# A graph network and a routed expert layer on one core: w2's low part, the one-hots of the histogram and the order of the scatters are changed

## The chip, the cores and the metric

The program runs on one core of one Trainium2 chip. The metric is its device time in microseconds. An execution's own time is slightly longer than the span of its trace, which runs from the first to the last recorded instruction.

## The reference, cut to what matters

```python
# x (6250, 256), dst (100000,) sorted node numbers, node_vec (6250,)
deg  = zeros(6250).at[dst].add(1.0);  c = deg / 6249
f    = [c, c*noise*0.1 + c, 1/(c + 1e-8), sqrt(c)]          # four features per node
feats = concat(f_i[:, None] * W_i[None, :] + b_i)            # (6250, 256)
x1   = x + relu(feats @ W1 + b1) @ W2 + b2
u    = layernorm(x1);  xn = layernorm(u) * gamma + beta
logits = xn @ Wr + br                                        # 8 experts, best 2, softmax over the two
y    = sum_e weight_e * (gelu(xn @ w1[e] + b1[e]) @ w2[e] + b2[e])   # 256 -> 512 -> 256
out  = x1 + y
```

All inputs and outputs are float32. Each node takes part in two of the eight experts.

## The kernel before, in words

The five engines run queues written out by hand; each engine goes through its own list in order and waits on semaphores. There is no planner.

**Histogram.** The 100000 destinations lie as 125 rows of 800. A destination is split into a high part (98 values) and a low part (64). For a chunk of 16 columns VectorE compares the two parts with running numbers and writes two bfloat16 one-hot tiles, `oh_hi` of 1568 and `oh_lo` of 1024 elements a row (function `onehots`, L690 and L693). TensorE then multiplies, for each of the 16 columns, the 98 columns of the high one-hot (stationary) with the 64 of the low one (moving) and adds all of it into `bank[0]` (function `count`, L1012). The tiles are laid out in quads: four neighbouring columns of destinations are innermost, so a stationary operand is read with a step of four elements. There are 50 chunks and four buffers; VectorE may be four chunks ahead.

**Weights.** float32 products are made from a high part (rounded to the form that TensorE takes) and a low part (the rest). For w2, SyncE loads one expert at a time into two staging buffers (L299, L336), ScalarE rounds it to `w2h` (L547) and GpSimd subtracts to give `w2l` (L444); a staging buffer is loaded again when its subtraction is done. w1 is kept raw (`w1r`, L295) and split when an expert is used (L605, L903).

**Splits of mix and bias.** TensorE multiplies the feature weights into a 5 x 256 matrix `mix`, ScalarE copies it out of PSUM (L553), and GpSimd splits it into three bfloat16 parts (L475 to L479); before that it splits the second bias b2 in the same way (L465 to L468) and places its parts with three DMAs (L470). GpSimd does this behind the eight subtractions and behind its constants (`ident`, `ones`, `below`, `three` and running numbers, L446 to L461). SyncE then places `mix` with six DMAs (L341).

**Features.** When all chunks are counted, VectorE computes the four features (L710 to L723), splits them into three bfloat16 parts (L726 to L730) and SyncE stores them to DRAM (L343) and loads them back in another layout (L328). TensorE multiplies them with `mix_rows` (L1043), then with the second layer (L1052, L1054), and VectorE adds x (L861).

**Routing.** The nodes go through in seven groups of seven tiles of 128 rows. When a group is routed (`dest_ready`), GpSimd scatters its tiles with indirect DMAs, two for each tile (function `scatter`, L494), to a region per expert in DRAM. The first five groups are scattered one after the other. Of the sixth group the first `BETWEEN = 3` tiles follow; the other four tiles and the seven of the last group are taken one at a time, one behind each of the first eleven outputs.

**Experts.** 56 slots of 256 rows. Each is loaded (L370), turned (L1108), multiplied with w1 (L1121 to L1123, 24 multiplications) and w2 (L1137 to L1139, 24), biased by VectorE (L942), weighted by ScalarE (L624) and added to the output in DRAM by two indirect DMAs of GpSimd (function `send_y`, L505 and L521). There are two output buffers, and a send waits for the landing of the one before.

## Time and profile before

| | |
|---|---|
| median of 3 runs | 635.57 us (633.71 to 637.18) |
| profiled execution, own time | 632.87 us |
| its span | 630.8 us |
| busy time: TensorE, VectorE, ScalarE, GpSimd | 541.7, 494.0, 357.9, 371.6 us |
| histogram on VectorE | 8.74 to 104.43 us |
| first features multiplied | 118.72 us |
| first expert multiplication (L1121) | 239.05 us |

Times in the rows are microseconds from the start of the span, in order start, duration, engine, line and operation. The bracket at the end of a row is the engine's idle time before it and what ended it. "x4" behind a row means that so many instructions stand merged in it. A time that stands for a mean of pipelined matrix multiplications isn't their spacing; the spacing follows from the merged row of a run of them.

### The profile page before, as it was taken

To read this page: it belongs to the slowest core of one execution; us is meant where nothing else is said; L and a number is where in the kernel's file an instruction comes from. 1 tells how busy PE (TensorE), PEld (TensorE's weight loads), DVE (VectorE), ACT (ScalarE), POOL (GpSimd) and SP (SyncE) were. 2 spreads that over 40 slices of the span, in tenths; PEclk is the share of its full clock that TensorE was granted. 3 is DMA by queue.
4 is the path that set the end of the run, shared out by engine and by line. 5 is a ranking of instruction groups with operands and counts; after the bars stand their busy time and mean duration, and the time that the engine had idled before them with its cause. 6 is when DMAs were issued, how large, how long until landed. Compare 5 with 4: busy or idle time off the path is not lost.

```text
span 630.8 us, 15715 instructions
## 1 busy us (share of the span) xinstructions
PE 541.7 (86%) x4415; PEld 510.5 (81%) x4416; DVE 494.0 (78%) x1200; ACT 357.9 (57%) x791; POOL 371.6 (59%) x325
## 2 busy tenths in 40 slices
PE   3995787499999768798989898999999999999960
PEld 3984686277777658798979898999999999999960
DVE  5999998167778778877878887888888887888830
ACT  0212300055555636677766786877787777777730
POOL 2577671001777777488886655565565566565654
PEclk9999999999999857899999999999999999999995
DMA  7643100822587455456665454545454454545442
GB/s 270 163 119 98 36 1 1 249 99 71 176 247 217 167 166 199 118 132 141 123 119 90 73 94 68 96 71 95 72 89 78 71 96 85 82 84 83 72 46 33
DMA packets 58792, 69.27 MB, mean 110 GB/s; under 512 B 13075, under 2 KB 45020, under 8 KB 58637
## 3 DMA queue, kind: packets, MB, share of 16 engines
q0 software_dynamic: 21344, 27.65, 24.6%
q1 hardware_dynamic: 37420, 41.31, 23.5%
q8 instruction: 10, 0.16, 0.1%
q14 instruction: 18, 0.14, 0.1%
HBM read 32.05 MB, written 36.87 MB: 109 GB/s over the span
## 4 chain that ended last, share of the span: by engine, by line
PE 38%; DVE 18%; issue 14%; DMA 12%; POOL 10%; DVEq 2%; ACT 2%; POOLq 1%; ACTq 1%; SPq 0%
DMA out_dram<-arena,y_row 11%; PE bank L1012 8%; POOL out_dram L521 7%; PE bank L1054 4%; PE bank L1121 4%; PE bank L1122 4%; PE bank L1123 4%; DVE arena L693 3%; PE bank L1138 2%; PE bank L1139 2%; PE bank L1137 2%; POOL routed L494 2%; PE bank L1072 2%; PE bank L1108 2%; DVE arena L690 2%
## 5 line engine op out<-in xcount | busy, mean ns | idle before, releaser
L521 POOL DMA_INDIRECT out_dram<-arena,y_row x112 | 194.2, 1734 | 34.9 <-issue 33.7
L494 POOL DMA_INDIRECT routed<-arena,dest x98 | 99.1, 1012 | 87.9 <-DVE dest L794 58.4
L611 ACT ACTIVATE hbuf<-bank,b1cur 128x256 f32<-128x256 f32 x224 | 99.7, 472 | 86.8 <-PE bank L1123 86.8
L1121 PE MATMUL bank<-xth,w1cur 128*128 128x256 f32 x448 | 131.4, 293 | 19.6 <-DVE xtl L912 19.5
L1137 PE MATMUL bank<-w2h,hth 128*128 x448 | 130.2, 291 | 0.0
L1123 PE MATMUL bank<-xth,w1cur 128*128 128x256 f32 x448 | 128.4, 287 | 0.0
L1122 PE MATMUL bank<-xtl,w1cur 128*128 128x256 f32 x448 | 128.3, 286 | 0.0
L1138 PE MATMUL bank<-w2l,hth 128*128 x448 | 125.9, 281 | 0.0
L1139 PE MATMUL bank<-w2h,htl 128*128 x448 | 125.8, 281 | 0.0
L1121 PEld LDWEIGHTS bank<-xth,w1cur 128*128 128x128 f32 x448 | 87.2, 195 | 25.3 <-issue 20.4
L1012 PE MATMUL bank<-arena 125*98 125x64 bf16 x800 | 77.6, 280 | 21.3 <-DVE arena L693 21.3
L1012 PEld LDWEIGHTS bank<-arena 125*98 125x98 bf16 x800 | 75.5, 188 | 23.4 <-DVE arena L693 22.9
L1122 PEld LDWEIGHTS bank<-xtl,w1cur 128*128 128x128 f32 x448 | 87.5, 195 | 0.0
L1123 PEld LDWEIGHTS bank<-xth,w1cur 128*128 128x128 f32 x448 | 87.5, 195 | 0.0
L1138 PEld LDWEIGHTS bank<-w2l,hth 128*128 128x128 f32 x448 | 84.6, 189 | 0.0
L1137 PEld LDWEIGHTS bank<-w2h,hth 128*128 128x128 f32 x448 | 84.5, 189 | 0.0
L1139 PEld LDWEIGHTS bank<-w2h,htl 128*128 128x128 f32 x448 | 84.3, 188 | 0.0
L923 DVE TENSOR_TENSOR htl<-hbuf,hth 128x512 fp32r<-128x512 f32 x112 | 77.3, 690 | 2.8 <-ACT hth L619 0.8
L505 POOL TENSOR_TENSOR fence<-fence 128x1 f32<-128x1 f32 x56 | 17.3, 309 | 95.2 <-DMA out_dram<-arena,y_row 73.3
L903 DVE TENSOR_TENSOR w1cur<-w1r,w1cur 128x1024 fp32r<-128x1024 f32 x56 | 68.8, 1228 | 0.0
L605 ACT CAST w1cur<-w1r 128x1024 fp32r x56 | 58.4, 1044 | 3.1 <-issue 3.1
L690 DVE TENSOR_TENSOR arena<-arena 125x1568 bf16<-125x1568 bf16 x50 | 58.3, 1165 | 0.2 <-PE bank L1012 0.2
(178 smaller groups left out, 917.4 us busy)
## 6 DMA issues: line engine op xcount, KB each, us to landing
xg<-routed SPq DMA_DIRECT2D x56, 259.0 KB, 2.9
arena<-in_x_dram SPq DMA_DIRECT2D x6, 896.0 KB, 6.7
w1r<-in_L_ffn_W_dram SPq DMA_DIRECT2D x2, 2048.0 KB, 12.8
hbuf<-in_L_ffn_W_dram SPq DMA_DIRECT2D x8, 512.0 KB, 3.9
out_dram<-arena SPq DMA_DIRECT2D x7, 512.0 KB, 3.6
routed<-pad_rows SPq DMA_DIRECT2D x9, 259.0 KB, 3.9
out_dram<-arena SPq DMA_DIRECT2D x6, 384.0 KB, 2.6
out_dram<-arena,y_row POOLq DMA_INDIRECT x112, 4.1
```

The costliest lines, as they stand in the source:

```text
L494: pool.indirect_dma_start(out=routed[:, :], out_offset=bass.IndirectOffsetOnAxis(dest[0:rows, g % RINGS, k, j:j + 1], 0), in_=ring[g % RIN ...
L521: pool.indirect_dma_start(out=out[:, :], out_offset=bass.IndirectOffsetOnAxis(y_row[:, q, h:h + 1], 0), in_=ybuf[:, q % 2, h, :], in_offse ...
L611: act.activation(hbuf[:, b, m, :], bank[2 + 2 * b + m // 2][:, (m % 2) * TILE:(m % 2 + 1) * TILE], ACT.Gelu, bias=b1cur[:, b, m:m + 1]).th ...
L690: dve.tensor_tensor(oh_hi[0:EP, b, :, :, :], dst_hi[0:EP, cols].rearrange("p (q t) -> p q t", t=QUAD).unsqueeze(2).to_broadcast([EP, quads ...
L923: dve.tensor_tensor(htl[:, b, m, :], hbuf[:, b, m, :], hth[:, b, m, :].bitcast(F32), ALU.subtract).then_inc(S["htl_ready"], 1)
L1012: mm = pe.matmul(bank[0][0:HI, 0:LO], oh_hi[0:EP, b, t // QUAD, :, t % QUAD], oh_lo[0:EP, b, t // QUAD, :, t % QUAD], start=False, stop=False)
L1121: pe.matmul(o, w1cur[:, b, 0, cols], xth[:, b, k, :], start=(k == 0), stop=False)
L1122: pe.matmul(o, w1cur[:, b, 0, cols], xtl[:, b, k, :], start=False, stop=False)
L1123: mm = pe.matmul(o, w1cur[:, b, 1, cols], xth[:, b, k, :], start=False, stop=(k == KD - 1))
L1137: pe.matmul(o, hth[:, b, k, tok], high, start=(k == 0), stop=False)
L1138: pe.matmul(o, hth[:, b, k, tok], low, start=False, stop=False)
L1139: mm = pe.matmul(o, htl[:, b, k, tok], high, start=False, stop=(k == KH - 1))
```

## The change

Four edits are made together.

1. **w2.** One DMA loads all of w2 into the place of `w2l`, ScalarE rounds from there to `w2h`, and VectorE, behind the split of the features, subtracts in place, expert by expert. The staging buffers go. TensorE waits for all eight before the first expert. The loads of w1 move behind this one; the small loads come first.
2. **Splits of mix and bias.** They move from GpSimd to VectorE, behind the last one-hot and ahead of the features. GpSimd keeps the constants and the three placing DMAs. The bias is loaded by SyncE. The semaphore `prep_done` goes; those that waited for it wait for `consts` or `bias_moved`.
3. **One-hots.** The tiles are contiguous by destination column. Destinations are stored twice side by side (`PAIR = 2`), so the innermost run is two elements. The stationary operand is 128 columns: the 98 of this column and the 30 behind them, which fall in rows 98 to 127 of `bank[0]` that nothing reads. 30 zeros stand behind each tile.
4. **Scatters.** `BETWEEN = 7`: the whole sixth group is scattered ahead of output 0, and the last group's tiles behind the outputs 0 to 6.

```diff
-QUAD = 4
+PAIR = 2
-BETWEEN = 3
+BETWEEN = 7
...
-        oh_hi = hist(4 * HI * OH_TILES // 2).bitcast(BF16).rearrange("p (b q j t) -> p b q j t", b=4, j=HI, t=QUAD)
+        OH_HI = OH_TILES * HI + P - HI
+        oh_hi = hist(4 * OH_HI // 2).bitcast(BF16).rearrange("p (b n) -> p b n", b=4)
...
-        dst_hi = hist(ECOLS // 2).bitcast(BF16)
+        dst_hi = hist(ECOLS).bitcast(BF16).rearrange("p (c u) -> p c u", u=PAIR)
...
@@ SyncE, behind load_x(0)
-            with sp.Fori(1, E // 2) as i:
-                for b in range(2):
-                    sp.wait_ge(S["w2_low"], 2 * i + b - 1)
-                    sp.dma_start(stage[b]...
+            sp.dma_start(w2l[:, :].bitcast(F32).rearrange("p (e k d) -> p e k d", e=E, k=KH),
+                         w2.rearrange("e (k p) d -> p e k d", p=P)).then_inc(S["w2_in"], 16)
+            for k in range(KD):
+                sp.dma_start(w1r[:, :]...
...
@@ GpSimd
-            with pool.Fori(0, E // 2) as i:
-                for b in range(2):
-                    e = 2 * i + b
-                    pool.wait_ge(S["w2_high"], e + 1)
-                    at = bass.ds(e * EW, EW)
-                    pool.tensor_tensor(w2l[:, at], stage[b], w2h[:, at].bitcast(F32), ALU.subtract).then_inc(S["w2_low"], 1)
...
+            pool.wait_ge(S["bias_split"], 1)
             for q in range(3):
                 pool.dma_start(b2g[32 * q:32 * q + 1, :], bias_p[:, q, :]).then_inc(S["bias_moved"], 16)
...
@@ ScalarE
+            act.wait_ge(S["w2_in"], 16)
+            for e in range(E):
+                act.copy(w2h[:, e * EW:(e + 1) * EW], w2l[:, e * EW:(e + 1) * EW].bitcast(F32)).then_inc(S["w2_high"], 1)
...
@@ VectorE
+            dve.tensor_copy(dst_hi[0:EP, :, :], hi_i[0:EP, :].unsqueeze(2).to_broadcast([EP, ECOLS, PAIR])).then_inc(S["dve_step"], 1)
...
+                hi, lo = [EP, OH_TILES, HI // PAIR, PAIR], [EP, OH_TILES, LO // PAIR, PAIR]
+                dve.tensor_tensor(oh_hi[0:EP, b, 0:OH_TILES * HI].rearrange("p (t j u) -> p t j u", t=OH_TILES, u=PAIR),
+                                  dst_hi[0:EP, cols, :].unsqueeze(2).to_broadcast(hi),
+                                  num_hi[0:EP, :, :].unsqueeze(1).to_broadcast(hi), ALU.is_equal)
...
@@ VectorE, behind the last one-hot
+            dve.wait_ge(S["mix_copied"], 2)
+            dve.wait_ge(S["gnn_in"], 16 * GNN_LOADS)
+            dve.wait_ge(S["bias_in"], 16)
+            dve.tensor_tensor(mix, mix, mix_bias, ALU.add)
+            dve.tensor_tensor(br_bc[:], br_bc[:], br_raw[:], ALU.add)
+            then(dve.tensor_copy(bias_p[:, 0, :], bias_f))
+            dve.tensor_copy(mix_parts[:, 0, :], mix)
+            then(dve.tensor_tensor(bias_f, bias_f, bias_p[:, 0, :], ALU.subtract))
+            dve.tensor_tensor(mix, mix, mix_parts[:, 0, :], ALU.subtract)
+            then(dve.tensor_copy(bias_p[:, 1, :], bias_f))
+            dve.tensor_copy(mix_parts[:, 1, :], mix)
+            then(dve.tensor_tensor(bias_f, bias_f, bias_p[:, 1, :], ALU.subtract))
+            dve.tensor_copy(bias_p[:, 2, :], bias_f).then_inc(S["bias_split"], 1)
+            then(dve.tensor_tensor(mix, mix, mix_parts[:, 1, :], ALU.subtract))
+            dve.tensor_copy(mix_parts[:, 2, :], mix).then_inc(S["mix_split"], 1)
...
-            dve.wait_ge(S["prep_done"], 1)
+            dve.wait_ge(S["bias_moved"], 48)
...
+            for e in range(E):
+                dve.wait_ge(S["w2_high"], e + 1)
+                at = slice(e * EW, (e + 1) * EW)
+                dve.tensor_tensor(w2l[:, at], w2l[:, at].bitcast(F32), w2h[:, at].bitcast(F32), ALU.subtract).then_inc(S["w2_low"], 1)
...
@@ TensorE
-                    mm = pe.matmul(bank[0][0:HI, 0:LO], oh_hi[0:EP, b, t // QUAD, :, t % QUAD],
-                                   oh_lo[0:EP, b, t // QUAD, :, t % QUAD], start=False, stop=False)
+                    mm = pe.matmul(bank[0][:, 0:LO], oh_hi[0:EP, b, t * HI:t * HI + P],
+                                   oh_lo[0:EP, b, t, :], start=False, stop=False)
```

## Rows read from the trace of the kernel before

**Rows 1.** The head of the page.
```profile
span 630.8 us, 15715 instructions
```

**Rows 2.** Windows by stage: window, then busy us per engine, clock, DMA share, GB/s.
```profile
36.00:72.20 36.20, 24.42 (x245) 23.51 (x244) 35.99 (x27) 12.12 (x14) 25.26 (x8) 1.00 0.29 87
...
257.00:357.00 100.00, 88.67 (x714) 86.63 (x715) 79.54 (x173) 69.58 (x153) 77.17 (x64) 0.98 0.57 114
357.00:600.00 243.00, 237.95 (x1981) 234.95 (x1980) 204.41 (x459) 189.56 (x420) 143.72 (x114) 1.00 0.49 82
```

**Rows 3.** Timeline, start of the histogram: start us, us, engine, line, operation.
```profile
7.55 0.58 DVE L680 CAST arena<-arena 125x800 bf16<-125x800 int32 x1
...
8.74 0.98 DVE L690 TENSOR_TENSOR arena<-arena 125x1568 bf16<-125x1568 bf16 x1
...
14.70 0.97 DVE L690 TENSOR_TENSOR arena<-arena 125x1568 bf16<-125x1568 bf16 x1
```

**Rows 4.** Timeline, within the histogram and its last one-hot.
```profile
47.41 5.81 POOL L444 TENSOR_TENSOR w2l<-hbuf,w2h 128x1024 f32 x2 [3.57 <-ACT w2h L547]
...
50.93 3.13 DVE L690 TENSOR_TENSOR arena<-arena 125x1568 bf16<-125x1568 bf16 x1
...
103.75 0.68 DVE L693 TENSOR_TENSOR arena<-arena 125x1024 bf16<-125x1024 bf16 x1
```

**Rows 5.** Timeline, bias and mix splits, then features to first residual addition.
```profile
85.80 1.50 POOL L470 DMA_DIRECT2D arena<-arena  x3 [0.30 <-POOL arena L468]
...
89.15 0.10 POOL L472 MEMSET fence<- 128x1 f32 x1 [1.85 <-DMA arena<-arena]
...
95.73 4.40 SPq L341 DMA_DIRECT2D arena<-arena  x6
...
106.28 0.23 DVE L710 TENSOR_SCALAR arena<-bank 98x64 f32<-98x64 f32 x1 [1.86 <-PE bank L1033]
...
109.57 0.49 DVE L727 TENSOR_TENSOR arena<-arena 98x320 f32<-98x320 f32 x1
...
110.98 0.33 DVE L730 CAST arena<-arena 98x320 bf16<-98x320 f32 x1
...
118.72 0.58 PE L1043 MATMUL bank<-arena 30*128 30x128 bf16 x4 [12.48 <-DMA arena<-feat_dram]
...
121.77 0.42 DVE L861 TENSOR_TENSOR arena<-arena,bank 128x256 f32<-128x256 f32 x1 [10.40 <-PE bank L1054]
```

**Rows 6.** Timeline at L824 and L827, and the instructions of L903 by source.
```profile
225.40 0.33 DVE L824 TENSOR_TENSOR arena<-slot_no,cum 128x160 f32<-128x160 f32 x1
...
226.00 0.32 DVE L827 TENSOR_TENSOR arena<-arena,jump 128x160 f32<-128x160 f32 x1
...
L903 DVE TENSOR_TENSOR w1cur<-w1r,w1cur x56: 1224/1225/1293, 235.1 to 597.9; 128x1024 fp32r<-128x1024 f32 x56
```

**Rows 7.** Timeline, TensorE in the histogram and in the places step.
```profile
86.11 4.66 PE L1012 MATMUL bank<-arena 125*98 125x64 bf16 x48 [0.44 <-DVE arena L693]
...
152.99 0.37 PE L1081 MATMUL bank<-both,ones 128*128 128x64 bf16 x7
```

**Rows 8.** The DMA issues of the page: KB each, us to landing.
```profile
hbuf<-in_L_ffn_W_dram SPq DMA_DIRECT2D x8, 512.0 KB, 3.9
```

**Rows 9.** Timeline of GpSimd around the outputs.
```profile
252.26 0.97 POOL L494 DMA_INDIRECT routed<-arena,dest  x1 [0.30 <-issue]
...
258.50 0.68 POOL L505 TENSOR_TENSOR fence<-fence 128x1 f32<-128x1 f32 x1 [5.27 <-ACT arena L624]
...
283.51 1.62 POOL L521 DMA_INDIRECT out_dram<-arena,y_row  x1 [0.16 <-issue]
...
290.89 1.62 POOL L521 DMA_INDIRECT out_dram<-arena,y_row  x1 [0.16 <-issue]
...
348.10 1.57 POOL L521 DMA_INDIRECT out_dram<-arena,y_row  x1 [0.48 <-issue]
...
352.57 1.57 POOL L521 DMA_INDIRECT out_dram<-arena,y_row  x1 [0.16 <-issue]
```

More of the change, by code:

```diff
@@ L34 @@
 GNN_LOADS = 15
-BETWEEN = 3
+BETWEEN = 7
 SIGNALS = """
-    dst_in small_in gnn_in zeroed numbers consts prep_done spare_sent bias_moved rows_zeroed
-    beta_bc_ready w1_in b1_in b2_in mix_ps mix_copied mix_split mix_placed wrg_ready
+    dst_in small_in gnn_in zeroed numbers consts spare_sent bias_in bias_split bias_moved rows_zeroed
+    beta_bc_ready w2_in w1_in b1_in b2_in mix_ps mix_copied mix_split mix_placed wrg_ready
     w2_high w2_low onehot onehot_used degree sqrt_in sqrt_out feats_ready feat_kept
@@ L135, in gnn_ffn_kernel @@
         weight = sb("weight", [P, 4, 2], F32)
-        stage = [hbuf[:, b, :, :].rearrange("p k n -> p (k n)") for b in range(2)]
         gb = sb("gb", [P, 2, KD], F32)
@@ L250, in gnn_ffn_kernel @@
         sent = [sem(f"s_sent{r}") for r in range(RINGS)]
-        stage_w2 = [sem(f"s_stage_w2_{b}") for b in range(2)]
         xg_in = [sem(f"s_xg_in{r}") for r in range(2)]
@@ L293, in _ @@
             sp.dma_start(gb[:, 1, :], beta.rearrange("(k p) -> p k", p=P)).then_inc(S["small_in"], 16)
-            for k in range(KD):
-                sp.dma_start(w1r[:, :].rearrange("p (e k h) -> p e k h", e=E, k=KD)[:, :, k, :],
-                             w1[:, k * P:(k + 1) * P, :].rearrange("e p h -> p e h")).then_inc(S["w1_in"], 16)
-            for b in range(2):
-                sp.dma_start(stage[b].rearrange("p (k d) -> p k d", k=KH), w2_dram[b]).then_inc(stage_w2[b], 16)
             sp.dma_start(wr_raw, wr.rearrange("(k p) e -> p k e", p=P)).then_inc(S["gnn_in"], 16)
@@ L332, in _ @@
             load_x(0)
[L333 to L337 removed]
+            sp.dma_start(w2l[:, :].bitcast(F32).rearrange("p (e k d) -> p e k d", e=E, k=KH),
+                         w2.rearrange("e (k p) d -> p e k d", p=P)).then_inc(S["w2_in"], 16)
+            for k in range(KD):
+                sp.dma_start(w1r[:, :].rearrange("p (e k h) -> p e k h", e=E, k=KD)[:, :, k, :],
+                             w1[:, k * P:(k + 1) * P, :].rearrange("e p h -> p e h")).then_inc(S["w1_in"], 16)
             sp.wait_ge(S["mix_split"], 1)
@@ L346, in _ @@
             sp.wait_ge(S["feat_kept"], 16)
-            sp.wait_ge(S["prep_done"], 1)
+            sp.wait_ge(S["bias_moved"], 48)
             load_features(0)
@@ L436, in _ @@
                 pool.tensor_copy(beta_bc[:, k, :], gb[:, 1, k:k + 1].to_broadcast([P, P])).then_inc(S["beta_bc_ready"], 1)
-            with pool.Fori(0, E // 2) as i:
-                for b in range(2):
-                    e = 2 * i + b
-                    pool.wait_ge(S["w2_high"], e + 1)
-                    at = bass.ds(e * EW, EW)
-                    pool.tensor_tensor(w2l[:, at], stage[b], w2h[:, at].bitcast(F32), ALU.subtract).then_inc(S["w2_low"], 1)
             then(pool.memset(ident[:], 0.0))
@@ L461, in _ @@
             then(pool.memset(b2g, 0.0))
[L463 to L468 removed]
+            pool.memset(fence[:], 0.0).then_inc(S["consts"], 1)
+            pool.wait_ge(S["consts"], 1)
+            pool.memset(fence[:], 0.0).then_inc(S["carried"], 1)
+            pool.wait_ge(S["bias_split"], 1)
             for q in range(3):
                 pool.dma_start(b2g[32 * q:32 * q + 1, :], bias_p[:, q, :]).then_inc(S["bias_moved"], 16)
[L471 to L486 removed]
             def scatter(g, first=0, end=GROUP):
@@ L542, in _ @@
         def _(act):
-            with act.Fori(0, E // 2) as i:
-                for b in range(2):
-                    act.wait_ge(stage_w2[b], 16 * i + 16)
-                    act.copy(w2h[:, bass.ds((2 * i + b) * EW, EW)], stage[b]).then_inc(S["w2_high"], 1)
+            act.wait_ge(S["w2_in"], 16)
+            for e in range(E):
+                act.copy(w2h[:, e * EW:(e + 1) * EW], w2l[:, e * EW:(e + 1) * EW].bitcast(F32)).then_inc(S["w2_high"], 1)
             act.wait_ge(S["small_in"], 32)
@@ L1005, in _ @@
             pe.wait_ge(S["zeroed"], 1)
+            pe.wait_ge(S["numbers"], 3)
             zero_b = zeros.bitcast(BF16)
-            pe.matmul(bank[0][0:HI, 0:LO], zero_b[0:EP, 0:HI], zero_b[0:EP, 0:LO], start=True, stop=False)
+            pe.matmul(bank[0][:, 0:LO], zero_b[0:EP, 0:P], zero_b[0:EP, 0:LO], start=True, stop=False)
             def count(c, b):
@@ L1032, in _ @@
                 count(c, c % 4)
-            pe.matmul(bank[0][0:HI, 0:LO], zero_b[0:EP, 0:HI], zero_b[0:EP, 0:LO], start=False, stop=True).then_inc(S["degree"], 1)
+            pe.matmul(bank[0][:, 0:LO], zero_b[0:EP, 0:P], zero_b[0:EP, 0:LO], start=False, stop=True).then_inc(S["degree"], 1)
             def hidden(t):
@@ L1083, in places @@
                 mm.then_inc(S["pos_ps"], 1)
-            pe.wait_ge(S["prep_done"], 1)
+            pe.wait_ge(S["consts"], 1)
+            pe.wait_ge(S["bias_moved"], 48)
             pe.wait_ge(S["mix_placed"], 6 * 16)
```

53 lines of the change are left out of this document (14 added, 39 removed).

## The prediction

> **What bounds the kernel now.** The profiled execution spans 630.8 us [rows 1] and its own time is 632.87 us, 2.1 us around the span. I read the windows by stage first, then the timeline of the first 123 us, then the waits of GpSimd around the first output. Three stages matter. (a) The histogram, 8.74 to 104.43 us: VectorE writes two one-hot tiles per chunk (L690, L693), TensorE multiplies them sixteen times (L1012). VectorE has no idle time there, while TensorE is busy 24.4 of 36.2 us in the middle of it [rows 2]: VectorE sets the end. A free chunk takes 1.49 us: the L690 of chunk 0 starts at 8.74 and that of chunk 4 at 14.70 [rows 3]. Fifty such chunks would take 74.5 us; the stage takes 103.75 + 0.68 - 8.74 = 95.7 [rows 3, 4], so 21.2 us are lost. They are lost under GpSimd's work: while it subtracts w2 (L444, 47.41 to 53.22), an L690 takes 3.13 us in place of 0.97 [rows 3, 4]. Eight subtractions hit VectorE about once each for 2.2 us, 17 us; the rest falls on the constants and the bias and mix splits. (b) From the last one-hot to the first features multiplied, 104.43 to 118.7 [rows 4, 5]: a chain VectorE, SyncE, DMA, TensorE, in which VectorE ends at 111.31 and then idles 10.40 us until 121.77 [rows 5]. (c) The experts: TensorE is busy 237.95 of 243 us from 357 on, but 88.67 of 100 us between 257 and 357 [rows 2], where GpSimd issues outputs and late scatters in turn.
>
> **The change, part by part.**
>
> *w2's low part leaves GpSimd.* The eight L444 and the splits of bias and mix no longer run beside the one-hots. What stays beside them are the constants and the beta copies, small GpSimd work that now runs in the first 16 us. I estimate 0.5 us for them (between 0 and 2.2 us, the most that one L444 costs a one-hot [rows 4]). The gain of the histogram is 21.2 - 0.5 = 20.7 us.
>
> *One-hots with pairs.* L690 and L693 keep their element counts (1568 and 1024) and their bfloat16 type; only the innermost run falls from four to two, and the edge's number is read again for each pair of a row. The nearest rows for re-reading one word: L824, which takes each slot number eight times in a row, needs 0.33 us for 160 elements, and L827, which does not, 0.32 [rows 6]. So I take no change. The other bound is that the pairs stop being taken two at a time: a 128x1024 float32 subtraction takes 1.225 us (L903 [rows 6]) where the bfloat16 L693 of 1024 elements takes 0.68 [rows 4], so L693 +0.54, L690 by its size +0.83, 1.37 us a chunk, 69 us in all. The layouts cost something ahead of the loop: the two casts now write 1600 elements. The present one takes 0.58 us for 800 [rows 3]; a doubled cast adds at most its own 0.58 and I take 0.4 each, +0.8 us (bounds 0 and 2).
> L824 re-reads a word at full rate [rows 6], but with one float32 operand only. The Trainium skill ("Vector Engine (DVE) Microarchitecture Reference", Measured stream behaviour on trn2) says that a port streams at full rate only while elements come in runs of at least two adjacent 4-byte words, and gives 1.73 against 1.054 ns a column for one stream that hops every element. The old quad is such a run, the new pair is one word. If re-reading a word counted as a hop, a chunk would by that rule take about 1.6 times as long, an estimate of 45 us over the stage; that is the rival below, and the trace so far speaks against it.
>
> *128 stationary columns.* TensorE needs 93 ns per multiplication now: 48 take 4.66 us, (4.66 - 0.28)/47 [rows 7]; sixteen make 1.49 us, as long as VectorE's chunk, so it must not get slower. The trace has the new shape, 128x128 bfloat16 stationary with 64 moving columns, in L1081: seven in 0.37 us [rows 7], about 30 ns each. So a chunk takes TensorE 0.5 to 0.7 us and the tail behind the last one-hot (104.43 to 106.28, 1.85 us [rows 4, 5]) falls to under 1 us. That gain is covered by the next item. Upper bound: the time goes with the columns, 128/98 of 93 ns = 122 ns, 1.95 us a chunk; a rival.
> The 30 ns of L1081 are what makes me expect this [rows 7]. The Trainium skill ("TensorE: Matmul & The Clock Gate", Weight-path perf modes) has a fast weight load only for 128 columns that are not float32, about twice as fast; by it alone the estimate would be some 50 ns, 0.8 us a chunk, and VectorE would still bound; rule and row agree on that, and the row decides the number.
>
> *Mix and bias splits on VectorE, behind the last one-hot.* Twelve operations in two interleaved chains: the additions and subtractions at 0.34 to 0.5 us, the casts at 0.2 to 0.33 (L727 0.49 and L730 0.33 at 320 elements [rows 5]; these have 256), five full-size additions and subtractions, six casts and the small one: 5 x 0.40 + 6 x 0.25 + 0.2 = 3.7 us (3.0 to 5.0). Queued behind them on VectorE is the whole feature chain. TensorE's tail lies beside them, so the features start 3.7 us after the last one-hot in place of 1.85: +1.85 us. Behind bias_split GpSimd issues three DMAs; before, issue to landing took 85.80 to 89.15, 3.35 us [rows 5]. bias_split comes at about +3.0, so bias_moved at +6.5, and VectorE asks for it at +3.7 + 2.9 = +6.6: I take 0.2 us of wait (0 to 1.5). SyncE issues the six mix rows, 4.40 us [rows 5], from +3.7 to +8.1, and features are ready at +8.9: just in time. Were it late, each 0.1 us would pass on.
>
> *w2's low part on VectorE in the gap.* Eight times 1.225 us (L903, same size and kind [rows 6]) is 9.8 us and the gap is 10.40 [rows 5]. It fits with 0.6 us to spare, and w2 is then long converted. Price 0; if the cover is missing, 0.5 to 2 us.
>
> *Loads.* The small loads come 9 us sooner, w2 and w1 later. A w2 load of 512 KB takes 3.9 us from issue to landing [rows 8]; eight of them 31 us. Even if SyncE came to it only at 36 us, w2 would be in by 67 and ScalarE's eight conversions, about 1 us each, done by 76, before 84 us when VectorE asks for the mix behind them. w1 is wanted at 230. Price 0.
>
> *Seven tiles of the sixth group ahead of output 0.* Up to 252.26 GpSimd scatters at 1.27 us each; it ends there and idles 5.27 us for output 0 [rows 9]. Eight more scatters are 10.2 us, so output 0 leaves at about 263.7 instead of 258.50: 5.2 us late. It has two buffers, so VectorE first feels it two slots later. In return the last four steps of those with a scatter in them (7.4 us each, 283.51 to 290.89 [rows 9]) lose it, and without one GpSimd can follow at 4.5 (348.10 to 352.57 [rows 9]), under TensorE's own 6.4 us a slot (1981 multiplications in 243 us [rows 2], 52 a slot). TensorE loses 11.3 us of 100 in this stretch, against 2.1 per 100 later [rows 2]: at most 9.2 us can be won, at most 5.2 lost. The first sends get later, the last ones sooner; I take -1 us.
>
> **Sum.** -20.7 + 0.8 + 1.85 + 0.2 + 0 - 1 = -18.85, say -18.8 us. The profiled execution's own 632.87 would become 614.1. The median of the runs shown is 635.57, 2.7 us above it; from that I forecast 616.8 us.
>
> **The rivals.**
> *The one-hots get slower (slower than before).* Place: L690 and L693. Every 0.1 us on a chunk costs 5 us; from +0.38 us a chunk the gain is gone. At the full price of 1.37 us a chunk, 617 + 69 = 686 us. For it: no row has two bfloat16 streams in pairs with a re-read word. Against it: L824 and L827, and unchanged element counts. Chance 0.07 for anything above +0.38.
> *TensorE takes the histogram over.* At 122 ns the fifty chunks take 97.6 us from about 11.3, to 109 instead of 105.9; the splits hide behind it, so about +3 - 1 = +2 us, 638. Only L1081's 30 ns speaks against it, strongly, though its tiles start aligned and the new ones lie 196 bytes apart. Chance 0.04.
> *The late output costs.* Output 0's 5.2 us pass on whole and nothing is won: 616.8 + 1 + 5.2 = 623; with the gap overrun by 2 us, 625. For it: the send of one output waits for the landing of the one before, so GpSimd has little room to catch up. Chance 0.15.
> *More is won at the sends.* Half of the 9.2 us: 613. Chance 0.08.
> *The forecast,* 612 to 622 us: 0.66.
>
> The change reaches what it claims in any case but the first two. Range: 609 to 627, which leaves out both slow rivals and little else. About 0.5% (3 us) is what a measurement here can tell from no change. Faster by more than that: 0.66 + 0.15 + 0.08 = 0.89, less 0.01 for several small costs at once, 0.88; the first rival slower 0.07 and the second 0.02 of its 0.04 make 0.09; within 0.5%: 0.03.
>
> **What would show it.** Right: fifty L690 (now on another line) of 0.97 us without one of 3 us, the last one-hot near 85 us, VectorE's eight subtractions ending before its first residual addition with idle time left, the first expert multiplication 17 to 18 us sooner, and TensorE's idle time between the first output and the twelfth not above 11 us. Wrong: a chunk period above 1.6 us, TensorE's one-hot multiplications without idle time between chunks, the mix splits above 5 us, or SyncE's feature store later than feats_ready.

## The result and the profile after

The changed kernel takes **616.88 us** (median of 4 runs, 616.18 to 619.18), the kernel before beside it 635.62 us (633.71 to 637.18): the ratio is 0.9713 with a 95% interval from 0.9676 to 0.9750. The forecast was 616.8. Timed twice more, beside the experiments, the same kernel gave 618.04 (ratio 0.9723 [0.9694, 0.9753]) and 617.79 (0.9710 [0.9668, 0.9752]), so 18 to 19 us are won. A few executions beside the experiments fell in a slower state of about 660 us, and the ratios leave them out.

The two profiled executions lie closer together. That of before took 632.87 us, 2.7 below its median; that of after took 616.51, only 0.4 below its own. Trace against trace the change is worth 16.4 us, and the steps below have to add up to that, not to 18.7.

The page of after: its head, and of its second part the granted clock of TensorE in 40 slices of the span, in tenths (it reads 1.00 up to the first clock record of a trace, see the last section):

```profile
span 614.5 us, 15635 instructions
...
PEclk9995555999999569899999999999999999999995
```

The timeline of after: start us, us, engine, line, operation, out<-in, count, [idle before <- releaser]. L656 and L659 are the one-hots (before L690 and L693), L999 their multiplications (L1012), L676 to L687 the splits, L716 the subtractions of w2, L847 the first residual addition (L861), L461 a scatter (L494), L488 a send (L521).

```profile
8.42 1.11 DVE L646 CAST arena<-arena 125x1600 bf16<-125x1600 int32 x1
9.45 1.07 DVE L647 CAST arena<-arena 125x1600 bf16<-125x1600 int32 x1
10.55 0.98 DVE L656 TENSOR_TENSOR arena<-arena 125x1568 bf16<-125x1568 bf16 x1
...
12.29 1.04 PE L999 MATMUL bank<-arena 125*128 125x64 bf16 x16 [8.81 <-DVE arena L659]
...
37.64 1.02 PE L1013 MATMUL bank<-arena 128*128 128x8 f32 x4
38.51 3.57 PE L999 MATMUL bank<-arena 125*128 125x64 bf16 x64
42.31 0.68 PE L999 MATMUL bank<-arena 125*128 125x64 bf16 x16 [0.22 <-DVE arena L659]
...
84.71 0.68 DVE L659 TENSOR_TENSOR arena<-arena 125x1024 bf16<-125x1024 bf16 x1
85.31 0.41 DVE L676 TENSOR_TENSOR arena<-arena,xg 5x256 f32<-5x256 f32 x1
...
85.45 1.03 PE L999 MATMUL bank<-arena 125*128 125x64 bf16 x16 [0.45 <-DVE arena L659]
...
86.29 0.24 PE L1020 MATMUL bank<-pad_rows 125*128 125x64 bf16 x1
...
88.59 1.77 POOL L453 DMA_DIRECT2D arena<-arena  x3 [72.49 <-DVE arena L685]
...
88.85 0.21 DVE L691 TENSOR_SCALAR arena<-bank 98x64 f32<-98x64 f32 x1
...
92.11 0.33 DVE L707 CAST arena<-arena 98x320 bf16<-98x320 f32 x1 [0.39 <-DMA arena<-arena]
...
93.89 0.33 DVE L711 CAST arena<-arena 98x320 bf16<-98x320 f32 x1
94.13 9.16 DVE L716 TENSOR_TENSOR w2l<-w2l,w2h 128x1024 fp32r<-128x1024 f32 x8
...
101.71 0.58 PE L1030 MATMUL bank<-arena 30*128 30x128 bf16 x4 [15.18 <-DMA arena<-feat_dram]
...
104.76 0.42 DVE L847 TENSOR_TENSOR arena<-arena,bank 128x256 f32<-128x256 f32 x1 [1.40 <-PE bank L1041]
...
222.13 0.58 PE L1109 MATMUL bank<-xth,w1cur 128*128 128x256 f32 x1 [3.06 <-DVE xtl L898]
...
244.61 1.49 POOL L461 DMA_INDIRECT routed<-arena,dest  x1 [0.30 <-issue]
246.12 0.21 POOL L472 TENSOR_TENSOR fence<-fence 128x1 f32<-128x1 f32 x1
246.50 1.63 POOL L488 DMA_INDIRECT out_dram<-arena,y_row  x1 [0.17 <-POOL fence L472]
```

The instructions of L656 and of L999 by source (shortest/median/longest ns, first and last start). Of fifty one-hots the longest is 1.06 us; beside the L690 of 3.13 us [rows 4] this is the whole gain in one row.

```profile
L656 DVE TENSOR_TENSOR arena<-arena x50: 959/961/1058, 10.6 to 83.8; 125x1568 bf16<-125x1568 bf16 x50
...
L999 PE MATMUL bank<-arena x800: 192/242/243, 12.3 to 86.2; 125*128 125x64 bf16 x160
```

Windows of after: window, its length, busy us (count) of PE, PEld, DVE, ACT, POOL, then granted clock, DMA share, GB/s.

```profile
13.00:45.00 32.00, 23.39 (x351) 19.09 (x347) 32.00 (x44) 8.73 (x13) 2.38 (x11) 1.00 0.98 303
50.00:84.00 34.00, 23.60 (x368) 19.97 (x366) 34.00 (x47) 0.00 (x0) 0.00 (x0) 0.50 0.00 0
...
240.00:340.00 100.00, 90.63 (x725) 88.86 (x724) 79.13 (x176) 70.38 (x157) 73.96 (x61) 0.97 0.57 113
340.00:583.00 243.00, 237.05 (x1969) 233.75 (x1968) 203.75 (x455) 188.07 (x416) 144.26 (x114) 1.00 0.49 81
...
242.00:246.00 4.00, 1.81 (x8) 1.82 (x9) 3.92 (x9) 0.62 (x1) 3.33 (x3) 0.69 0.28 100
246.00:250.00 4.00, 4.00 (x21) 4.00 (x20) 2.50 (x6) 1.75 (x4) 3.48 (x4) 0.50 0.76 180
```

The window 240:340 answers to 257:357 of before [rows 2]: TensorE idles 9.4 us of it instead of 11.3.

The milestones in us, each a start in the timeline, but the last one-hot its end; "output ready" is the end of ScalarE's work on that output, "end" the end of the span:

| | before | after | difference |
|---|---|---|---|
| first one-hot | 8.74 | 10.55 | +1.81 |
| last one-hot | 104.42 | 85.39 | -19.03 |
| features start | 106.28 | 88.85 | -17.43 |
| features ready | 111.31 | 94.22 | -17.09 |
| first features multiplied | 118.72 | 101.71 | -17.01 |
| first residual addition | 121.77 | 104.76 | -17.01 |
| first expert multiplication | 239.05 | 222.13 | -16.92 |
| output 14 ready | 358.40 | 340.48 | -17.92 |
| end | 630.79 | 614.48 | -16.31 |

All of the gain is made by the last one-hot, 1.6 us of it goes back to the splits, and from there on the two traces run in parallel, to a microsecond either way.

### The profile page after: what moved, and what is told of

The parts are those of the page before. It is cut to its first block, busy times and chain, and to the rows that moved or that the text cites. A ratio compares the mean times of both kernels' runs of the same rounds, so it can differ in the third digit from the quotient of the medians.

```text
span 614.5 us, 15635 instructions
## 1 busy us (share of the span) xinstructions
PE 515.1 (84%) x4415; PEld 478.4 (78%) x4416; DVE 486.0 (79%) x1220; ACT 353.1 (57%) x788; POOL 321.8 (52%) x303
## 4 chain that ended last, share of the span: by engine, by line
PE 35%; DVE 21%; issue 16%; DMA 14%; POOL 6%; DVEq 3%; ACT 2%; POOLq 1%; ACTq 0%; SPq 0%
DMA out_dram<-arena,y_row 12%; PE bank L1109 5%; PE bank L1041 4%; PE bank L1111 4%; PE bank L1110 4%; POOL out_dram L488 4%; DVE arena L659 3%; DVE arena L656 3%; PE bank L1126 3%; PE bank L1127 3%; PE bank L1125 3%; PE bank L1096 2%; PE bank L1059 2%; DVE stats L849 1%; DVE htl L909 1%
## 5 line engine op out<-in xcount | busy, mean ns | idle before, releaser
L488 POOL DMA_INDIRECT out_dram<-arena,y_row x112 | 195.0, 1741 | 35.4 <-issue 35.0
L461 POOL DMA_INDIRECT routed<-arena,dest x98 | 98.5, 1005 | 76.9 <-DVE dest L780 47.3
L999 PE MATMUL bank<-arena 125*128 125x64 bf16 x800 | 50.3, 239 | 30.1 <-DVE arena L659 30.1
L999 PEld LDWEIGHTS bank<-arena 125*128 125x128 bf16 x800 | 43.2, 128 | 37.3 <-DVE arena L659 37.3
L928 DVE TENSOR_TENSOR arena<-bank,arena 128x512 f32<-128x512 f32 x56 | 38.7, 691 | 24.9 <-DVE weight L920 9.1
```

The source lines that it names most:

```text
L461: pool.indirect_dma_start(out=routed[:, :], out_offset=bass.IndirectOffsetOnAxis(dest[0:rows, g % RINGS, k, j:j + 1], 0), in_=ring[g % RIN ...
L488: pool.indirect_dma_start(out=out[:, :], out_offset=bass.IndirectOffsetOnAxis(y_row[:, q, h:h + 1], 0), in_=ybuf[:, q % 2, h, :], in_offse ...
L999: mm = pe.matmul(bank[0][:, 0:LO], oh_hi[0:EP, b, t * HI:t * HI + P], oh_lo[0:EP, b, t, :], start=False, stop=False)
```

## The experiments

They were run in three groups, each on a chip of its own: the first repeat of the changed kernel, three scatters, quads, and the splits on GpSimd; then the four from "Four more subtractions in the gap" to "Contiguous one-hots with 98 columns"; then the second repeat with the last three kernels. Each ratio is against the kernel before on the same chip. It is an estimate of its own and not exactly the quotient of the two medians; the bracket is its 95% interval, and 0.001 of it is 0.6 us. The aim was to price each of the edits alone, to test what the splits and the subtractions cost in their new places, and to see what is left to win.

### The changed kernel again

No edit. Run twice, as a yardstick for the others of its group.

> The changed kernel itself, run beside the next three so that they have a reference on the same chip. Expected 616 to 618 us, with the last one-hot at 85.4 us and the send of output 14 at 342 us.

> The changed kernel once more, beside the next three as their reference on the same chip: 616 to 618.5 us.

Measured: 618.04 us (615.10 to 620.29, 6 runs), ratio 0.9723 [0.9694, 0.9753], and 617.79 us (615.99 to 618.87, 6 runs), ratio 0.9710 [0.9668, 0.9752]. From the first expert multiplication to the end the three traces of this one kernel take 392.35, 392.40 and 391.88 us, and the trace of before 391.74. So no gain of the forecast's 1 us shows in the expert stage. Nor could one trace show it: over the traces of all the kernels here, which differ in that stage in nothing but the number of scatters, it takes 391.7 to 399.4 us.

### Three scatters between, not seven

```diff
-BETWEEN = 7
+BETWEEN = 3
```

> The changed kernel with BETWEEN = 3 again, nothing else. Theory A (the prediction's): the seven early tiles win 1 us, so this is 1 us slower than the changed kernel, 618. Theory B (from the trace of the changed kernel): outputs 1 to 14 win 3.0 us over their distance in the kernel before, but the later first output goes with 3.4 us more of half clock and 1.7 us lost ahead of output 1. Then this kernel has output 1 about 2 us sooner and output 14 about 1 us later than the changed one, net 1 us slower. Rival C: the half clock around 245 us has nothing to do with the scatters; then output 1 stays where it is and this is 3 us slower, 620.

Measured: 616.61 us (615.07 to 619.28), ratio 0.9703 [0.9675, 0.9731], beside 618.04 with seven: the intervals cover each other. The trace shows both halves of the mechanism. Counted from the first expert multiplication, output 5 is ready after 55.7 us with three and 57.4 (58.8 in the repeat) with seven, but output 14 after 121.0 and 118.4 (118.2). The early half holds wherever it can be tested: output 5 comes after 55.2 to 55.7 us in the three traces with three scatters (this one, the kernel before, edit 1 alone) and after 57.1 to 60.4 in the others. The late half doesn't: output 14 comes after 118.5 us in edit 1 alone, which has three scatters too, and after 118.2 to 122.2 with seven.

### Quads and 98 columns again

The one-hots, their numbers and the multiplications as in the kernel before, all else as in the changed one.

```diff
-PAIR = 2
+QUAD = 4
...
-                    mm = pe.matmul(bank[0][:, 0:LO], oh_hi[0:EP, b, t * HI:t * HI + P],
+                    mm = pe.matmul(bank[0][0:HI, 0:LO], oh_hi[0:EP, b, t // QUAD, :, t % QUAD],
...
```

> The changed kernel with the one-hots of the kernel before: quads, 98 stationary columns read with a step of four, casts of 800 elements. Theory A: edit 3 only costs, because VectorE sets the chunk's time and the mix splits cover TensorE's tail. Then the first one-hot starts 1.05 us sooner, TensorE again takes 1.49 us a chunk with its tail of 1.85 us hidden behind 3.46 us of splits, and the kernel is 1 us faster than the changed one, 616. Rival B: with TensorE at 1.49 us a chunk and VectorE at 1.49, each waits for the other now and then; the stage gets longer and the kernel is equal or slower than the changed one, 617 to 620.

Measured: 617.00 us (615.29 to 619.84), ratio 0.9711 [0.9681, 0.9740]: no difference. The timeline shows both sides of this small account:

```profile
83.21 0.68 DVE L657 TENSOR_TENSOR arena<-arena 125x1024 bf16<-125x1024 bf16 x1
...
87.61 0.27 PE L1017 MATMUL bank<-pad_rows 125*98 125x64 bf16 x1
87.92 0.23 DVE L689 TENSOR_SCALAR arena<-bank 98x64 f32<-98x64 f32 x1 [0.49 <-PE bank L1017]
```

TensorE is behind again, and VectorE, with its splits done, waits 0.49 us for it. Against that the two casts of 800 elements save about 0.8 us at the start. The edit to pairs and 128 columns shows no worth in time here.

### The splits on GpSimd

Edit 1 kept, but the bias and mix splits where they were, on GpSimd beside the one-hots.

```diff
+            pool.wait_ge(S["bias_in"], 16)
+            then(pool.tensor_copy(bias_p[:, 0, :], bias_f))
+            for q in range(2):
+                then(pool.tensor_tensor(bias_f, bias_f, bias_p[:, q, :], ALU.subtract))
+                then(pool.tensor_copy(bias_p[:, q + 1, :], bias_f))
...
+            then(pool.tensor_tensor(mix, mix, mix_bias, ALU.add))
...
-            then(dve.tensor_copy(bias_p[:, 0, :], bias_f))
-            dve.tensor_copy(mix_parts[:, 0, :], mix)
```

> The changed kernel with the splits of mix and bias on GpSimd again, beside the one-hots; w2's low part stays on VectorE. Theory A: GpSimd's sixteen small operations delay VectorE's one-hots by 4 to 6 us (in the kernel before 14 chunks between 72 and 96.5 us took 24.3 us in place of 20.9, and the constants are in that), and the features start 1.85 us in place of 3.46 after the last one-hot and have no wait of 0.4: +4 to +6 - 2.0 = 2 to 4 us slower than the changed kernel, 619 to 621. Rival B: GpSimd's small operations fit between VectorE's; then the last one-hot stays near 85.5 and this is 2 us faster.

Measured: 621.47 us (619.96 to 622.98), ratio 0.9775 [0.9749, 0.9800], 3.4 us over the changed kernel beside it; the two intervals just touch. The one-hots grew by only 1.5 us (76.31 against 74.83), but GpSimd did not get to work. Its timeline:

```profile
44.00 43.01 POOL L458 TENSOR_TENSOR arena<-arena,xg 5x256 f32<-5x256 f32 x1 [16.06 <-ACT br_bc L534]
87.09 0.20 POOL L459 TENSOR_TENSOR br_bc<-br_bc,br_raw 128x8 f32<-128x8 f32 x1
...
87.82 0.63 POOL L462 TENSOR_TENSOR arena<-arena 5x256 f32<-5x256 f32 x1
```

An addition of 256 elements took 43.01 us; a subtraction of the same size behind the one-hots (L462) took 0.63. It ended at 87.01, 0.58 us behind VectorE's last one-hot (86.43), so it seems to have got its turn only then. Not one L670 or L673 in that time was longer than usual. The mix was therefore split only at 90.2, its rows were placed from 90.33 on, and the features were stored at 94.75: the first of them was multiplied 9.03 us after they were ready, against 7.49 in after. That accounts for 0.7 us at the first features multiplied (102.19 against 101.45 in the repeat beside it), and the first expert multiplication comes only 0.9 us later. The rest arises in the expert stage, where nothing of this kernel differs: this trace, of the slowest of its six runs, takes 399.4 us from there to the end, not 392.4. It has four stretches of half clock in that stage, 13.7 us together, where the repeat has two of 6.8 us together; the 6.8 us more can cost half of themselves, 3.4 us, an estimate. What brings them about, and whether the other runs have them, no trace shows. Neither theory had a starved GpSimd in it.

### Four more subtractions in the gap

```diff
             for e in range(E):
                 dve.wait_ge(S["w2_high"], e + 1)
                 at = slice(e * EW, (e + 1) * EW)
+                if e < 4:
+                    then(dve.tensor_tensor(htl[:, e % 2, :, :].rearrange("p k n -> p (k n)"), w2l[:, at].bitcast(F32),
+                                           w2h[:, at].bitcast(F32), ALU.subtract))
```

> The changed kernel with four more subtractions of 128x1024 in the gap on VectorE, whose results nothing reads (written to htl, which the experts overwrite later). Theory A: VectorE has 1.4 us left in the gap, four more take 4 x 1.25 = 5.0 us, so the first residual addition comes 3.6 us later and the kernel is 3.6 us slower than the changed one, 620 to 621. Rival B: the delay is taken up later, because VectorE's idle time in the stage behind catches up; then the first expert multiplication moves by under 1 us.

Measured: 621.52 us (619.90 to 622.78, 4 runs), ratio 0.9786 [0.9759, 0.9812], 3.6 us above the 617.9 of the two repeats; these ran on other chips, but the intervals of the ratios don't overlap. Timeline:

```profile
102.11 5.77 DVE L719 TENSOR_TENSOR w2l<-w2l,w2h 128x1024 fp32r<-128x1024 f32 x5
...
107.86 0.41 DVE L850 TENSOR_TENSOR arena<-arena,bank 128x256 f32<-128x256 f32 x1
```

Four subtractions are 4 x 1.225 = 4.9 us; 1.4 us of room lay in the gap [L847 of after], and 4.9 - 1.4 = 3.5. The first residual addition comes 14.09 us after the features are ready instead of 10.54, +3.55, with no idle time ahead of it, and the whole kernel is 3.6 us slower. The gap is a wall: within it VectorE works for nothing, beyond it at full price.

### Edit 1 alone

Quads, 98 columns, splits on GpSimd and three scatters: what is left of the change is w2's low part in the gap and the order of the loads.

```diff
-PAIR = 2
+QUAD = 4
...
-BETWEEN = 7
+BETWEEN = 3
...
+                then(pool.tensor_tensor(bias_f, bias_f, bias_p[:, q, :], ALU.subtract))
+                then(pool.tensor_copy(bias_p[:, q + 1, :], bias_f))
```

> Edit 1 alone: w2's low part on VectorE in the gap and the order of the loads; quads, splits of mix and bias on GpSimd, BETWEEN = 3 as before. Theory A: it carries nearly the whole gain, because what slowed the one-hots were GpSimd's w2 subtractions. Then fifty chunks take 75 to 77 us, the last one-hot is near 86, and the time is 618 to 621. Rival B: the bias and mix splits on GpSimd were as costly as w2's; then the stage takes 80 us or more and the time is 624 or above.

Measured: 618.14 us (616.78 to 618.80), ratio 0.9725 [0.9706, 0.9745]; the kernel before beside it took 636.25. Edit 1 alone brings 18.1 us, as much as all four. It moves the loads of w1 and w2 too, but the trace of before leaves no doubt what slowed the one-hots: the eight that take 2.8 us or more, 17.0 us too much together, are those that ran beside an L444, and up to 38.79 us, while loads and ScalarE were at work but the first subtraction was still held up (last section), none was longer than usual. GpSimd's same addition was not starved here, and VectorE paid instead:

```profile
44.13 0.75 POOL L456 TENSOR_TENSOR arena<-arena,xg 5x256 f32<-5x256 f32 x1 [17.29 <-ACT br_bc L532]
...
44.22 1.50 DVE L668 TENSOR_TENSOR arena<-arena 125x1568 bf16<-125x1568 bf16 x1
```

The one-hots took 78.62 us, 3.5 more than with quads and the splits on VectorE (75.13). The first features are multiplied at 102.80 against 100.48 there; 0.6 of these 2.3 us come from a later first one-hot. So the move of the splits is worth some 1.7 us in these traces, and the times can't tell it. With edits 3 and 4 made, the same move was worth 3.4 us ("The splits on GpSimd"), so its worth isn't a fixed number: it depends on whether GpSimd gets its turn.

### The bias split ahead of the one-hots

The bias is loaded first and split on VectorE before the destinations are there.

```diff
+            dve.wait_ge(S["bias_in"], 16)
+            then(dve.tensor_copy(bias_p[:, 0, :], bias_f))
+            then(dve.tensor_tensor(bias_f, bias_f, bias_p[:, 0, :], ALU.subtract))
+            then(dve.tensor_copy(bias_p[:, 1, :], bias_f))
+            then(dve.tensor_tensor(bias_f, bias_f, bias_p[:, 1, :], ALU.subtract))
+            dve.tensor_copy(bias_p[:, 2, :], bias_f).then_inc(S["bias_split"], 1)
...
```

> The changed kernel with its bias split moved to the start: the bias is loaded right behind the destinations and VectorE splits it before it begins the histogram, where it idled until 7.1 us; behind the last one-hot it splits only mix. Theory A: seven operations in place of twelve, about 2.3 us in place of 3.46, and no wait of 0.39 us for bias_moved: features ready 1.5 us sooner after the last one-hot (7.3 in place of 8.8 us); if the early split ends before the destinations land, all 1.5 us arrive, 615.5 to 616.5. Rival B: the bias lands later than the destinations, the early split then delays the first one-hot by 1 to 1.7 us and nothing is won, 617.

Measured: 617.14 us (616.07 to 619.21), ratio 0.9719 [0.9698, 0.9739]: no gain. Timeline:

```profile
6.51 0.28 DVE L642 CAST arena<-arena 1x256 bf16<-1x256 f32 x1 [6.38 <-DMA arena<-in_L_gnn_b_dram]
...
8.38 0.56 DVE L648 TENSOR_SCALAR arena<-arena 125x800 int32<-125x800 int32 x1
...
11.47 0.98 DVE L662 TENSOR_TENSOR arena<-arena 125x1568 bf16<-125x1568 bf16 x1
```

A load of one row landed no sooner (6.38) than the destinations do, so the split pushed the first one-hot to 11.47. Behind the last one-hot only 2.19 us remained, 1.3 less than in after, and the wait for the placed bias was gone (5.01 us of features, not 5.37). What was saved at one end was paid at the other.

### Contiguous one-hots with 98 columns

```diff
-                    mm = pe.matmul(bank[0][:, 0:LO], oh_hi[0:EP, b, t * HI:t * HI + P],
+                    mm = pe.matmul(bank[0][0:HI, 0:LO], oh_hi[0:EP, b, t * HI:t * HI + HI],
...
```

> The changed kernel with contiguous one-hots but 98 stationary columns in place of 128. Theory A: TensorE's 53 ns per multiplication come from the 128 columns; with 98 they go back to 93 ns, 1.49 us a chunk, and TensorE lags behind the last one-hot by 3 to 4 us. Rival B: they come from the contiguous read in place of the step of four; then the spacing stays at 53 ns or below. The time is 616 to 619 in both.

Measured: one run of 617.74 us. In the timeline TensorE multiplies without idle time:

```profile
49.74 4.52 PE L999 MATMUL bank<-arena 125*98 125x64 bf16 x52
...
85.98 0.27 PE L1020 MATMUL bank<-pad_rows 125*98 125x64 bf16 x1
```

Over a longer stretch 285 of them take 26.42 us, 92.7 ns each, as before [rows 7]. That stretch follows VectorE's pace of 1.49 us a chunk; free of it is the last chunk, where the one-hot ends at 84.57 and L1020 starts at 85.98: 1.41 us for sixteen, 88 ns. In after the same stretch, 85.39 to 86.29, is 0.90 us, 56 ns. Within a chunk the multiplications start 84 ns apart here, 53 in after and 93 with quads. So the columns do most of it, and the contiguous one-hots 9 ns. TensorE is done at 86.25, 1.7 us behind the last one-hot and not the 3 to 4 expected, and VectorE's splits only at 88.03: with 98 columns the slower TensorE is still hidden.

### The bias split in the gap, with seven and with five scatters

The bias is split after the features are ready, ahead of w2; two of the eight subtractions of w2 move behind the first two residual additions to make room.

```diff
+            then(dve.tensor_copy(bias_p[:, 0, :], bias_f))
+            then(dve.tensor_tensor(bias_f, bias_f, bias_p[:, 0, :], ALU.subtract))
...
+            low_w2(0, E - 2)
...
+                    if t < 2:
+                        low_w2(E - 2 + t, E - 1 + t)
```

> The changed kernel with the bias split moved into the gap behind the features (its two tiles lie elsewhere, so that neither the features' split nor the loads of the features wait for the placed bias), and the last two of the eight w2 subtractions moved behind the first two residual additions. Theory A: behind the last one-hot only mix is split, 2.2 us in place of 3.46, and the wait of 0.39 us goes; the five bias operations, 1.75 us, take the place of two subtractions, 2.3 us, which lie in VectorE's idle time beside the second and third tile. The first features are multiplied 16.2 us after the last one-hot is written less 1.6 us = 14.7 in place of 16.3, and the kernel is 1.6 us faster than the changed one, 615 to 616. Rival B: the two moved subtractions delay the residual additions and give 1 us back, or the placed bias arrives late; 616.5.

> The same with BETWEEN = 5. Theory A: with 3 the outputs up to 9 come 2 to 3 us sooner and those from 14 on 2 us later than with 7; with 5 both are about halved, and the time is that of the kernel ahead of this within 1 us. Rival B: 5 keeps both gains and is 1 to 2 us faster, 614.

Measured: 617.07 us (614.04 to 619.38), ratio 0.9682 [0.9637, 0.9727], with seven; 616.01 us (614.83 to 616.92), ratio 0.9678 [0.9637, 0.9720], with five; the changed kernel beside them 617.79. The edit does its work up to the gap: in the first, the features start 2.13 us after the last one-hot, not 3.41, and the first are multiplied at 99.82, not 100.98. In its timeline the subtractions end early and 2.54 us are idle:

```profile
93.39 6.88 DVE L716 TENSOR_TENSOR w2l<-w2l,w2h 128x1024 fp32r<-128x1024 f32 x6
...
102.87 0.42 DVE L849 TENSOR_TENSOR arena<-arena,bank 128x256 f32<-128x256 f32 x1 [2.54 <-PE bank L1045]
```

At the first expert multiplication 0.7 us are left of 1.2, which is less than the traces of the changed kernel differ by on that way (126.7 to 128.8 us from the ready features). In time no gain shows with seven. With five scatters the median is the lowest of all, 1.8 us under the changed kernel's, but the intervals overlap: it is a candidate and not shown to be faster.

### The kernel before with seven scatters between

```diff
-BETWEEN = 3
+BETWEEN = 7
```

> The kernel before with BETWEEN = 7 and nothing else: edit 4 alone. Theory A (the prediction's term): 1 us faster, 635, within the noise. Theory B: as in the changed kernel the later first output costs half clock and 2 to 3 us up to output 9, and outputs from 14 on win 1 to 3 us; together 0 to 2 us faster. Rival C: the later output goes through to the end, 5 us slower, 641.

Measured: 635.97 us, ratio 0.9999 [0.9970, 1.0029]. Edit 4 alone changes nothing that can be measured; the interval of 1.9 us to either side doesn't exclude the 1 us of theory A. Rival C is refuted. Counted from the first expert multiplication, the first send starts 4.3 us later (24.6 against 20.3), output 5 is ready after 57.1 us in place of 55.3, output 14 after 118.2 in place of 119.4, and the end comes after 393.6 in place of 391.7. The price early is shown by the other traces too; the gain at output 14 is no larger than kernels with one number of scatters differ by, and here it is gone by the end.

## Why the prediction was right, and where it was not

**The histogram, -20.7 us.** Measured 95.68 to 74.84, -20.84, against -20.7: right in size and cause. The 0.5 us allowed for the constants were 0.3, since GpSimd's constants lie beside the first four chunks only, up to 16 us. The chunk with pairs takes 1.49 us, and L656's median is 961 ns; so the rival of slower one-hots is dead, and that of TensorE as the bound too, with 1.04 us a chunk at most. Runs of one 4-byte word, re-read for each pair, cost nothing beside the quads' two. The Trainium skill ("Vector Engine (DVE) Microarchitecture Reference", Measured stream behaviour on trn2) asks for runs of at least two words; the trace does not bear it out for a stream that re-reads its word.

**The casts, +0.8 us.** The first one-hot came 1.81 us later. From the first cast to the first one-hot it is 2.13 us, before 1.19: +0.94, so the term was a little small. The other 0.87 us lies ahead of the first cast, 0.77 of it in when the destinations landed (VectorE's first operation starts at 7.23 instead of 6.46). That varies from run to run and belongs to no kernel: the changed kernel's third trace has its first one-hot at 9.67, and the kernel before with seven scatters at 9.59, not 8.74. A forecast made against one trace takes such luck with it.

**128 columns.** The step that gave TensorE "0.5 to 0.7 us" a chunk holds for a few chunks only: sixteen multiplications take 0.68 us at 42.31 and at 43.80, (0.68 - 0.19)/15 = 32 ns each, near the 30 ns of L1081 [rows 7]. In nearly all others they take 1.04, 53 ns each, and single ones 242 ns instead of 192. L1081 had been at the engine's faster level, and I took that for granted. The tail was to be under 1 us and is 86.53 - 85.39 = 1.14. Neither moved the time, since the splits cover 3.4 us there, and quads with 98 columns are as fast. By its durations the kernel of 98 columns runs at the slower level too (last section), so like for like 128 columns are faster by a factor of 1.6, 53 against 84 ns; the factor of 2.6 to the 32 ns has the clock in it. The Trainium skill ("TensorE: Matmul & The Clock Gate", Weight-path perf modes) gives the fast weight load about a factor of two and only to 128 columns; the 1.6, of whole multiplications and not of the load alone, lies below it.

**Splits, +1.85, and the wait, +0.2.** 3.46 us from the last one-hot to the features, before 1.86: +1.60. The wait for the placed bias is the [0.39] ahead of L707: GpSimd issues its three DMAs at 88.59 and VectorE goes on 3.5 us later. Both within their bounds.

**The gap, 0.** Eight subtractions in 9.16 us rather than 9.8, 1.40 us to spare rather than 0.6; w2 was long converted. The four added subtractions show by their 3.6 us that the cover was read rightly, and where it ends.

**The sends, -1 us.** This is the step that failed, as far as the runs can tell. TensorE's idle time in its 100 us did fall, from 11.3 to 9.4 us, more than the 1 us forecast, and output 14 is 1.0 us sooner against the first expert multiplication. GpSimd's scatters run without idle time into output 0 (244.61, 246.12), whose send starts 24.4 us after the first expert multiplication instead of 20.3; the rival in which this passes on whole is refuted as well. But nothing of what is won reaches the end either: that takes 392.35 us from there, before 391.74. The two experiments on the number of scatters show no gain either, but their intervals, some 2 us to either side, would hide one of 1 us.

What the later output costs can be read in the windows. The clock is at half behind an idle stretch of TensorE around output 0: in after TensorE is busy 1.81 us of 242:246, and the clock is at 0.50 in 246:250. Windows of before:

```profile
259.00:263.00 4.00, 2.68 (x17) 2.69 (x18) 3.33 (x9) 0.91 (x3) 3.38 (x3) 0.83 0.29 33
263.00:267.00 4.00, 4.00 (x28) 4.00 (x27) 2.63 (x7) 2.75 (x8) 1.99 (x2) 0.75 0.86 228
```

At half clock (1.2 GHz) 21 multiplications fill 4 us, where 28 fit at 0.75. The half stretch is 6.8 us long in after and 3.4 in before, and between outputs 0 and 1 pass 11.15 and 9.48 us. The first repeat has 3.4 us of it there too, and 9.37 us between these outputs, but then a second stretch from 258.99 to 262.41, and 17.1 us between outputs 1 and 3 where after has 12.3. Its windows:

```profile
254.00:258.00 4.00, 2.27 (x20) 2.07 (x18) 2.70 (x6) 2.41 (x7) 3.33 (x3) 1.00 0.67 156
...
259.00:262.00 3.00, 2.46 (x11) 2.46 (x12) 2.11 (x6) 0.00 (x0) 2.28 (x4) 0.50 0.50 120
```

This holds over all fourteen traces: in the first 50 us of the expert stage the three with three scatters have 3.4 us of half clock, the eleven with five or seven have 6.8 or more, and outputs 0 to 3 take 21.8 to 21.9 us in the former and 23.1 to 28.5 in the latter. Half of the 3.4 us more, 1.7 us, is an estimate of what they cost, and it is more than the 1 us forecast. The prediction had no price for the clock. At the other end the one trace of before is lucky: from output 14 on it takes 272.39 us, less than any of the other thirteen (273.06 to 277.18). What moves that part stays open.

**The sum.** The forecast was -18.85 against the trace of before. That trace to that of after: +1.81 - 20.84 + 1.60 + 0.34 up to the ready features, +0.17 to the first expert multiplication and +0.61 behind it, -16.3 in all. So the terms were 2.5 us too good, 0.9 of it ahead of the first cast and 1.6 the sends and what lies behind them. The median was still met to 0.1 us, because I added before's whole distance of its trace from its median, 2.7 us, to a kernel whose own distance was 0.4. In part that was luck: the repeats, at 618.04 and 617.79, lie 1.0 to 1.2 us above the forecast.

## What to carry to other kernels

When an engine without idle time sets the end, look for its few overlong instructions and for what runs beside them: here eight of 2.2 us extra were worth nearly all that four edits brought, and the same work was free in a gap of the same engine. A gap has an exact size; fill it to that and count everything beyond at full price. And hold a sum against a trace apart from a forecast of the median: half a percent can lie between the two.

## What the runs showed of the hardware

GpSimd beside a VectorE that issues back to back two-input operations can be held up for as long as these go on: 43.01 us for an addition whose size takes 0.63 us otherwise, while the same addition in another run got in at once (0.75 us) and stretched VectorE's one-hot to 1.50. In the kernel before it was there as well; the first two subtractions of w2, which take 5.81 us later on [rows 4], needed:

```profile
22.45 21.39 POOL L444 TENSOR_TENSOR w2l<-hbuf,w2h 128x1024 f32 x2 [14.17 <-ACT w2h L547]
```

The Trainium skill ("SBUF — State Buffer", Who interferes with whom) says that a VectorE instruction with two SBUF inputs contends with a GpSimd instruction that reads SBUF, and calls contention on the ports they share an exclusive lock. The long one-hots agree: the one of 3.13 us that starts at 50.93 ends at 54.06, 0.84 us behind the subtraction that had begun before it [rows 4]. The 43 us add that the one that waits may miss its turn for some twenty-eight chunks in a row. Why it got in at once in one kernel and not in the other stays open.

TensorE's clock has two levels, 1.2 and 2.4 GHz, and the granted clock of the page doesn't always tell which one the engine is at. It reads 1.00 up to the first clock record of a trace, and that record lies at 42.17 us in after, at 37.13 in its first repeat, but at 107.60 with 98 columns and at 125.09 in before. The durations tell more. In after the chunks take 1.04 us from 12.29 on, with TensorE idle 0.45 us in each 1.49, as they do later at 0.50, and 0.68 only from 42.31 to 45, right after TensorE had multiplied without a pause from 34.87 to 42.08. So they ran at the lower level from the start.

The kernels with 98 columns were at the lower level all through the histogram. The four small multiplications between the chunks take 1.02 us in before, as at 37.64 in after, and before's multiplications keep their 93 ns and 268 to 301 ns from the first chunk to the last, although it multiplied without a pause from 10.38 to 43.06:

```profile
10.38 23.99 PE L1012 MATMUL bank<-arena 125*98 125x64 bf16 x256 [5.79 <-DVE arena L693]
...
36.10 1.02 PE L1026 MATMUL bank<-arena 128*128 128x8 f32 x4
```

In the first repeat of the changed kernel the same four came just behind its first record of 1.00:

```profile
37.38 0.61 PE L1013 MATMUL bank<-arena 128*128 128x8 f32 x4
```

So the changed kernel's lower mean over the span, 0.909 instead of about 0.96, is not a loss: its trace has records in the histogram where the other's has none. Two of the six runs with quads and one of the five of edit 1 alone show 0.905 or 0.906 as well, and are no slower. And the lower level costs nothing here, since 1.04 us still lie inside VectorE's 1.49. A granted clock in the page, low or high, is a question to the durations of the stage, not an answer.
